# Zero products in front of TensorE steps in the second half of a vision tower on one core

**Profiler page.** One profiled execution on the slowest core, in us unless ns is written; L12 is line 12 of the kernel. 1 busy time (PEld: TensorE's weight loads), 2 busy tenths in 40 slices (PEclk: granted clock), 3 DMA queues, 4 the chain that ended last, 5 costly groups with the idle time before them and its releaser, 6 DMA issues.

```text
span 262.1 us, 3877 instructions
## 1 busy us (share of the span) xinstructions
PE 230.7 (88%) x1400; PEld 177.9 (68%) x1400; DVE 140.9 (54%) x401; ACT 71.0 (27%) x176; POOL 58.7 (22%) x143
## 2 busy tenths in 40 slices
PE   6989999999699889886959798959939999999994
PEld 4867888889687768665657577748418854555562
DVE  1657677565674762756344647585249765330212
ACT  1123332556764531142104310321001004220200
POOL 1179750355321410211210101021050080000000
PEclk9999999999999995799559958995577999999999
DMA  6998247900000000599999100000000000975002
GB/s 191 341 416 277 55 127 241 395 4 3 0 3 0 1 3 0 193 426 381 262 405 428 71 0 0 3 0 1 0 0 4 0 0 16 368 264 156 3 0 60
DMA packets 8771, 33.39 MB, mean 127 GB/s; under 512 B 1072, under 2 KB 2864, under 8 KB 6448
## 3 DMA queue, kind: packets, MB, share of 16 engines
q1 hardware_dynamic: 8752, 33.15, 35.3%
HBM read 32.75 MB, written 0.39 MB: 126 GB/s over the span
## 4 chain that ended last, share of the span: by engine, by line
PE 77%; DVE 8%; POOL 4%; DMA 4%; issue 3%; ACT 2%; SPq 1%; DVEq 0%; POOLq 0%
PE bank L411 10%; PE bank L648 6%; PE bank L633 6%; PE bank L934 6%; PE bank L908 5%; PE bank L402 5%; PE bank L535 4%; PE bank L560 3%; PE bank L712 3%; PE bank L942 3%; PE bank L513 3%; DMA bench<-patches 2%; PE bank L701 2%; PE bank L881 2%; PE bank L626 2%
## 5 line engine op out<-in xcount | busy, mean ns | idle before, releaser
L411 PE MATMUL bank<-desk,bench 118*126 118x256 f32 x190 | 43.2, 380 | 1.1 <-DMA desk<-conv_w 1.0
L411 PEld LDWEIGHTS bank<-desk,bench 118*126 118x126 f32 x190 | 34.8, 188 | 6.5 <-DMA desk<-conv_w 1.5
L402 PE MATMUL bank<-zeros 128*128 128x256 f32 x66 | 18.9, 450 | 1.1 <-POOL small L1854 1.1
L990 DVE TENSOR_REDUCE bench<-bench 118x70 f32<-118x630 f32 x19 | 14.8, 800 | 9.0 <-DMA bench<-patches 9.0
L1625 ACT ACTIVATE attic<-bank,cols 128x126 f32<-128x126 f32 x38 | 15.2, 452 | 12.3 <-PE bank L423 12.1
L402 PEld LDWEIGHTS bank<-zeros 128*128 128x128 f32 x66 | 14.9, 230 | 4.5 <-POOL small L1854 1.1
L1863 POOL TENSOR_SCALAR small<-small 96x2 f32<-96x2 f32 (+2 forms) x15 | 3.5, 231 | 63.5 <-DVE small L1201 41.4
L648 PE MATMUL bank<-layw,bench 128*96 128x256 f32 x48 | 16.8, 513 | 0.6 <-ACT bench L1681 0.6
L633 PE MATMUL bank<-bench,layw 128*128 128x192 f32 x72 | 14.9, 365 | 2.6 <-ACT bench L1681 2.2
L1681 ACT ACTIVATE bench<-bank 128x384 f32<-128x384 f32 x8 | 3.9, 490 | 45.3 <-PE bank L626 45.3
L633 PEld LDWEIGHTS bank<-bench,layw 128*128 128x128 f32 x72 | 13.4, 214 | 3.6 <-ACT bench L1681 2.9
(11 more groups left out here) (192 smaller groups left out, 433.6 us busy)
## 6 DMA issues: line engine op xcount, KB each, us to landing
attic<-experts SPq DMA_DIRECT2D x10, 1024.0 KB, 8.6
desk<-experts SPq DMA_DIRECT2D x6, 1024.0 KB, 14.4
bench<-patches SPq DMA_DIRECT2D x19, 315.0 KB, 3.9
desk<-tokenizer_w SPq DMA_DIRECT2D x4, 576.0 KB, 7.3
layw<-layer_w SPq DMA_DIRECT2D x1, 2184.0 KB, 11.4
attic<-bias SPq DMA_DIRECT2D x8, 256.0 KB, 12.4
cons<-constants SPq DMA_DIRECT2D x1, 1130.0 KB, 6.8
desk<-conv_w SPq DMA_DIRECT2D x5, 128.0 KB, 3.2
```

Of the source, the lines that this page charges most:

```text
L402: mm(bank[b][:, 0:C], zeros[:, 0:P], zeros[:, :], start=True, stop=True)
L411: i = mm(conv_bank[t % 2][0:TP, 0:C], xt[t % XRING][0:KP, k, :], convw[0:KP, k, :], start=(k == 0), stop=(k == KX - 1))
L990: dve.tensor_reduce(sums[0:KP, t * (KX * WT):(t + 1) * (KX * WT)], xt[t % XRING][0:KP].rearrange("p k (w n) -> p (k w) n", n=NWIN), AX.X, ...
```

**Starting point.**

- median of three runs: 263.39 us
- profiled execution: 263.92 us
- its span, first to last instruction: 262.1 us
- PE / PE weight loads busy: 230.7 / 177.9 us
- DVE / ACT / POOL busy: 140.9 / 71.0 / 58.7 us
- mean granted TensorE clock: 0.901 of full speed
- bytes read from HBM: 32.75 MB

**Computes.**

```python
h = _L0_tok_ref(x, ...)                                    # patches, local and global attention
h = concatenate([cls_tok, h], axis=1)                      # 64 x 6 x 256
h = h + _L0_attn_ref(_layernorm(h), ...)                   # gate, val, tanh state, scan over 6 tokens, W_o, + x
h = h + _L0_ffn_ref(_layernorm(h), weight)                 # product with a ternary matrix
h = h + _L1_attn_ref(_layernorm(h), ...)                   # 16 heads on a rank-64 latent, causal softmax
h = h + _L1_ffn_ref(_layernorm(h), ...)                    # gate scores, top 48 tokens of each of 8 experts, MLP
```

**Patch.** Eighteen calls of the helper are added between steps of PE's list, from `local_proj(1)` to `gate_scores(1)`, with 1 to 7 products each. Counted in the built program they are 45 products of a 128x128 zero weight with 256 zero columns. Three waits are added on PE, so that the bank of a call holds no data that is still read: for the last masked scores (bank 4) before `tokens_major(0)`, and for the copies of `val` (banks 3 and 7) before `ternary(0)` and before `turn_x(2, 0)`. Nothing else changes on any engine.

```diff
             attend(9)
+            pe.wait_ge(s("masked"), 2 * STEPS)
             tokens_major(0)
             values(1)
+            keep_warm(4, 1)
             local_proj(1)
+            keep_warm(4, 2)
             turn_x(0, 0)
             ternary_mean()
             val_and_gate(0)
             local_major(1)
+            keep_warm(4, 3)
             states(0)
             local_back(1)
+            keep_warm(4, 2)
             global_scores(1)
             global_values(1)
             mix(0)
             global_spread(1)
+            keep_warm(4, 4)
             global_proj(1)
+            keep_warm(4, 2)
             turn_x(1, 0)
             tokens_major(1)
+            pe.wait_ge(s("val_ready"), KC)
             ternary(0)
+            keep_warm(3, 5)
             turn_x(0, 1)
             val_and_gate(1)
             states(1)
+            pe.wait_ge(s("val_ready"), KC * G)
             turn_x(2, 0)
+            keep_warm(3, 1)
             latent_and_v(0)
             mix(1)
             head_products(0)
+            keep_warm(7, 2)
             att_scores(0)
             turn_x(1, 1)
             ternary(1)
+            keep_warm(7, 2)
             spread_att(0, 0)
             spread_att(0, 1)
             spread_att(0, 2)
+            keep_warm(7, 2)
             spread_att(0, 3)
             spread_att(0, 4)
             spread_att(0, 5)
+            keep_warm(7, 1)
             turn_x(2, 1)
+            keep_warm(7, 1)
             latent_and_v(1)
             head_products(1)
             latent_out(0)
             att_scores(1)
+            keep_warm(3, 5)
             turn_x(3, 0)
+            keep_warm(3, 1)
             gate_scores(0)
             spread_att(1, 0)
...
             spread_att(1, 5)
+            keep_warm(3, 3)
             latent_out(1)
+            keep_warm(3, 7)
             turn_x(3, 1)
+            keep_warm(3, 1)
             gate_scores(1)
             keep_warm(3, 24)
             pe.wait_ge(s("slots_ready"), 1)
```

**Estimate beforehand.** PE bounds the kernel, busy 230.7 of 262.1 us, with stretches at half clock. Savings of 4.6 + 5.3 + 2.1 + 0.8 = 12.8 less 3.6 spent give 9.2 us less: 254.2 us forecast, range 249.5 to 260.5.

**After the run.** Faster: a run takes 3.6% less time than it did.

The changed kernel took 254.42 us (median; 251.49 to 258.97), the kernel before 262.25 beside it: a ratio of 0.964, with 0.955 to 0.973 as its 95% interval. It is faster by 3.6%, and the forecast was 254.2. The ratio goes by those runs of each kernel that lie within 1.5% of its fastest, here 253.03 and 251.49 us for the changed one, while the medians are of all four runs of each and alone would give 0.970. The profiled execution took 253.03 us, 10.89 less than that of before.

The account below looks back on a forecast made before the run.

Parts of the forecast that it names:

- stretches 2 to 5: Half-clock spans at 124.7 to 138.3, 152.0 to 158.7, 175.9 to 189.5 and 193.0 to 199.7 us, where the added products stand.
- The rival in which gaps don't drop the clock: Stretches 2 to 4 stay at half clock and only stretch 5 goes; slower, 272.3 us, chance 0.05.
- Stretch 1: Half-clock span from 97.4 to 107.5 us, ahead of the change; predicted to stay.
- stretch 3: 152.0 to 158.7 us, around L701: clock still falls but returns sooner; 0.8 us saved, between a 1.7 loss and 1.7 gain.
- Stretch 2: 124.7 to 138.3 us, around `global_proj(1)` and `turn_x(0, 1)`: filled gaps keep the clock full; 4.6 us saved, bounds 3.5 to 5.3.
- Stretch 4: 175.9 to 189.5 us, from `gate_scores(0)` to `turn_x(3, 1)`: filled gaps keep the clock; 5.3 us saved, bounds 3.9 to 6.0.
- The three products before `latent_out(1)`: In stretch 4: counted as covered for the most part, since without them DVE's sums would be late next.
- Stretch 5: 193.0 to 199.7 us, behind the 3.95 us gap: seven products fill most of it; 2.1 us saved, bounds 0 to 2.3.
- the term of 1.05: In stretch 5: old zero products end 1.05 us after DVE's top selection; at full clock DVE is late, saving that.
- The eleven products: Products before steps with no gap or a short one, from L560 at 107.28 on: cost 3.6 us, bounds 2.0 to 4.2.
- The sum: Whole kernel: 12.8 us saved less 3.6 spent, 9.2 us less than the profiled execution's 263.92.

**Why the prediction was right, step by step.**

**What bounds the kernel.** PE's products at half clock were the time to be had: 40.6 us of stretches 2 to 5 went to 3.4, and the span with them. That the idle gaps are the cause at stretches 2 and 4 is shown by undoing: with the groups there out, the gaps, the 0.50 and 4.3 and 4.8 us between the same steps come back (4.2 and 5.75 by the medians). The rival in which gaps don't drop the clock falls by the same two runs. Stretch 1, filled later, agrees. At stretch 3 the gap is not the whole cause, since the fall stayed when it was filled.
The Trainium skill (TensorE: Matmul & The Clock Gate, section Why this matters for your kernels) warns of idle gaps between bursts that are longer than any here but the one of 3.95 us; by that rule alone the long one would be the one to fill. The runs say otherwise: some 1.5 us for the gap of 3.95, over 4 for those of 1.99 and 2.40, some 5 for that of 2.47.

**Stretch 2: 4.6 predicted, 4.6 found** (3.88 in the piece, and 0.70 for the two products before `turn_x(1, 0)`), and 4.3 by undoing it. The late step is the one named, DVE's chain before the L626 that now starts at 130.69, by 0.24.

**Stretch 4: 5.3 predicted, 4.9 in the piece, 4.8 by undoing it** (5.75 by the medians). The three products before `latent_out(1)` did not push DVE's sums onto the path: idle time before the next `turn_x` is 0.93 us, where 3.95 less seven products at 0.43 is 0.94.

**Stretch 5: 2.1 predicted, 1.5 found.** The mechanism is the one named, DVE late at the end of the selection. What failed is the term of 1.05, which took DVE's selection to be as long as before. The timelines of DVE, first the start of the selection in the kernel before, then its start and end in the changed one:

```profile
196.90 0.35 DVE L1535 TENSOR_SCALAR bench<-bench 8x384 f32<-8x384 f32 x1 [2.38 <-ACT bench L1729]
```

```profile
186.53 0.80 DVE L1556 TENSOR_SCALAR bench<-bench 8x384 f32<-8x384 f32 x1 [1.39 <-ACT bench L1750]
...
197.13 0.55 DVE L1576 TENSOR_TENSOR bench<-bench 8x384 f32<-8x384 f32 x1
```

From L626 to the selection's first instruction it is 2.33 us instead of 3.32, so 0.99 is saved of the 1.06 predicted for L626 and L724. But the selection lasts 11.15 us instead of 10.69, because this first instruction took 0.80 instead of 0.35. In all eleven profiles in which it took 0.80 or 0.81, POOL's MEMSET of 128x1024 ran beside it (here from 186.18 to 187.13, L2066); in that of the kernel before, the MEMSET (L2045) had ended 0.39 us earlier. No run takes the two apart, so that this is the cause is not shown.

**Stretch 3: 0.8 predicted, 1.1 found** (the piece grew by 0.10 although three products in it cost 1.22). The clock fell behind L701 and returned sooner, as forecast. That it did is partly luck: in the six profiles with the same two products before L701 the stretch was 3.4 us long three times, and 6.8, 6.8 and 10.2 the other times, against 6.7 before.

**The eleven products: 3.6 predicted, 3.0 found** between the steps, inside the bounds of 2.0 to 4.2; the medians give 2.0 and the ratios nothing. Among the mis-sized terms are those that rest on "no idle time" read off a modelled end: `turn_x(0, 0)` 0.54 instead of 0.86, `turn_x(1, 0)` 0.70 instead of 0.86. `states(0)` cost 0.50 instead of 0.8 (107.37 to 123.37 is 16.00 us, 107.82 to 123.32 is 15.50), and the one before `local_proj(1)` nothing: the clock was back by then, and the product stands in the 0.54 us that L560 waits with it (104.97 to 105.51) as without. The fourth `spread_att` and `turn_x(2, 1)` together cost 1.22 instead of 0.78, nearly the full time of three products.

**The sum.** 4.6 + 4.9 + 1.5 + 1.1 - 3.0 is 9.1 us against a predicted 9.2: the smaller cost of the eleven and the larger gain at stretch 3 make up for the smaller gains of stretches 4 and 5. The 1.8 more in the profiled execution are stretch 1, which the prediction held fixed. The mechanism was forecast, but the closeness is luck: four runs between 251.49 and 258.97 us don't fix a median to the 0.2 us by which it differs from the forecast.

**What to carry to other kernels.**

Read the granted clock by stretch, look for PE's idle time ahead of each fall, and fill that with zero products, as many as the idle time holds at full clock; here the gaps of 1.28, of 1.99 with 2.40, and of 2.47 us were each worth more (3.0 to 4.9 by the rows) than the one of 3.95 (1.5). Products in front of a step that is ready cost their full time and gave nothing: leaving eleven out and filling two gaps that the change had left took this kernel from a ratio of 0.964 to 0.950 and 0.945 (254.4 us to 248.4 and 248.9). Where a step's end is modelled, read the free time from starts (what follows a step, and how soon, at a place where nothing is waited for).

**What was not expected of the hardware.**

The same code does not fall at the same place in each execution. The kernel before fell near 124.7 us, behind a gap of 1.99; the kernel with only the longest gap filled, whose code is the same up to there but for one added wait, fell at 119.1, was back at 122.5, ran on at 0.99 behind that gap and fell again at 129.4. The run without the groups at stretch 4 has a stretch at 0.50 at 71.8 us, and those with only the longest gap and with the gap before stretch 3 filled have one near 71 us too; neither of the two main profiles has it in the code they share. So a single profile shows which gaps are dangerous, not which will bite: the kernel before ranged from 259.64 to 268.76 us over 17 runs of one job, while of twelve runs with both gaps filled eight lie within 247.7 to 249.5 and four between 250.4 and 253.2.

Idle time in front of a step is not all that counts. Behind the 16 products of 24 columns of `att_scores(0)` the clock fell in each of three profiles in which they followed without idle time (149.8, 145.0 and 145.8 us), in or 0.2 us behind the idle 0.58 us between the next L626 and L648. With three zero products among them, and the same 0.58 behind, it stayed at 1.00 in the one profile that there is. The same 16 products of `att_scores(1)` also follow without idle time in the changed kernel (165.58), with five zero products right behind them, and there it stayed at 1.00, as it did at the idle 0.58 before L633 at 131.82. So neither these narrow products nor so short an idle time dropped the clock alone. That the two together do is an inference.
